# Attention over an adjacency matrix: the last row tile is scored beside the weighing of its second predecessor

**Trace summary.** How to read it: one execution, slowest core, us unless ns; L and a number is a source line. 1 busy time by engine, 2 the same in 40 slices (tenths; PEclk the granted TensorE clock), 3 DMA queues, 4 the chain that set the end, 5 groups by cost and what they waited for, 6 DMA issues and landing times.

```text
span 745.6 us, 11541 instructions
## 1 busy us (share of the span) xinstructions
PE 723.2 (97%) x4240; PEld 403.2 (54%) x4240; DVE 407.5 (55%) x700; ACT 351.7 (47%) x511; POOL 1.4 (0%) x9
## 2 busy tenths in 40 slices
PE   3899999999999999999999999999999999999996
PEld 2675555555555555555555555555555555555553
DVE  5776555546555455555455545555555465555543
ACT  4677554333555533345554333455543335555342
POOL 0000000000000000000000000000000000000000
PEclk9999999999999999999999999999999999999999
DMA  9616989888888788887988787888877788885457
GB/s 314 238 69 170 241 202 214 208 171 213 219 224 221 208 210 189 184 219 209 234 209 208 201 187 196 220 213 231 212 211 191 177 209 220 223 222 116 83 118 125
DMA packets 285120, 147.82 MB, mean 198 GB/s; under 512 B 267952, under 2 KB 281008, under 8 KB 281008
## 3 DMA queue, kind: packets, MB, share of 16 engines
q1 hardware_dynamic: 284560, 147.09, 78.9%
q10 hardware_dynamic: 544, 0.52, 0.3%
HBM read 76.28 MB, written 4.19 MB: 108 GB/s over the span
## 4 chain that ended last, share of the span: by engine, by line
PE 91%; DVE 4%; ACT 3%; DMA 2%; issue 0%; DVEq 0%; ACTq 0%
PE ps_s L324 43%; PE ps_o L340 29%; PE ps_o L342 15%; PE ps_g L306 3%; PE ps_o L296 1%; DVE v_hl L538 1%; DMA parts_t<-parts 1%; DVE ht_lo L531 1%; DMA prob<-in_x_dram 1%; DVE bn L511 1%; ACT prob L400 1%; ACT prob L472 1%; ACT ht_hi L412 1%; PE ps_s L269 1%; DVE prob L564 0%; ACT parts L480 0%
## 5 line engine op out<-in xcount | busy, mean ns | idle before, releaser
L340 PE MATMUL ps_o<-v_hl,parts_t 128*128 128x512 f16 x1024 | 346.0, 379 | 2.5 <-DMA parts_t<-parts 2.5
L342 PE MATMUL ps_o<-v_hl,parts_t 128*128 128x256 f16 x1024 | 279.1, 273 | 0.0
L570 DVE TENSOR_TENSOR parts<-prob,parts 128x1024 f16<-128x1024 f32 x128 | 156.8, 1225 | 158.3 <-ACT parts L480 158.3
L564 DVE CUSTOM_DVE_ANT_0 prob<-ps_s,prob,p_max 128x1024 f32<-128x1024 f32 x96 | 123.0, 1282 | 145.5 <-PE ps_s L324 145.5
L324 PE MATMUL ps_s<-ht_hi,g_hi 128*128 128x512 f16 x512 | 194.1, 379 | 1.1 <-DVE ht_lo L531 1.1
L324 PE MATMUL ps_s<-ht_lo,g_hi 128*128 128x512 f16 x512 | 194.0, 379 | 0.0
L324 PE MATMUL ps_s<-ht_hi,g_lo 128*128 128x512 f16 x512 | 194.0, 379 | 0.0
L466 ACT ACTIVATE exp_bias<-p_max,neg_exp_scale 128x1 f32<-128x1 f32 x32 | 9.4, 294 | 347.1 <-DVE p_max L564 347.1
L340 PEld LDWEIGHTS ps_o<-v_hl,parts_t 128*128 128x128 f16 x1024 | 100.2, 98 | 120.4 <-DMA parts_t<-parts 3.3
L472 ACT ACTIVATE prob<-prob,exp_bias,exp_scale 128x1024 f32<-128x1024 f32 x128 | 158.7, 1240 | 1.1
L480 ACT CAST parts<-prob 128x1024 f16<-128x1024 f32 x128 | 133.8, 1045 | 6.2
(11 more groups left out here) (71 smaller groups left out, 275.0 us busy)
## 6 DMA issues: line engine op xcount, KB each, us to landing
prob<-in_adj_dram SPq DMA_DIRECT2D x32, 2048.0 KB, 7.9
prob<-in_x_dram SPq DMA_DIRECT2D x8, 512.0 KB, 11.0
x_out<-in_x_dram SPq DMA_DIRECT2D x32, 128.0 KB, 2.1
out_dram<-x_out SPq DMA_DIRECT2D x32, 128.0 KB, 2.4
parts_t<-parts SPq DMA_TRANSPOSE x128, 4.5
w_in<-in_L_gnn_W_Q_dram ACTq DMA_DIRECT2D x1, 256.0 KB, 5.1
w_in<-in_L_gnn_W_V_dram SPq DMA_DIRECT2D x1, 256.0 KB, 5.9
w_in<-in_L_gnn_W_K_dram ACTq DMA_DIRECT2D x1, 256.0 KB, 6.4
```

Source lines behind the costliest of these rows:

```text
L340: nc.tensor.matmul(ps_o[:, j % 2, :], parts_t[:, q, 0, col, :], v_hl[:, m, :], start=(m == 0), stop=False)
L342: last = nc.tensor.matmul(ps_o[:, j % 2, 0:D], parts_t[:, q, 1, col, :], v_hl[:, m, 0:D], start=False, stop=(m == TILES - 1))
L564: nc.vector.tensor_tensor_reduce(out=v, in0=ps_s[:, q % 2, :], in1=v, scale=1.0, scalar=start, op0=ALU.mult, op1=ALU.max, accum_out=p_max[ ...
L570: nc.vector.tensor_tensor(parts[:, q, 1, :], prob[:, j % ABUFS, q * PAIR:(q + 1) * PAIR], parts[:, q, 0, :], ALU.subtract).then_inc(low_do ...
```

**Timings so far.**

| | before |
|---|---|
| time, median of 3 | 746.89 us |
| profiled execution | 747.37 us |
| its span | 745.6 us |
| PE busy | 723.2 us (97%) |
| DVE busy | 407.5 us (55%) |
| ACT busy | 351.7 us (47%) |
| chain that ended last, by engine | PE 91%, DVE 4%, ACT 3%, DMA 2% |

**Reference program.**

```python
def reference(x, adj, W_Q, W_K, W_V):          # x 4096 x 256, adj 4096 x 4096, W 256 x 256, float32
    H = jnp.maximum(_layernorm(x, axis=-1), 0.0)
    HQ = H @ W_Q
    HK = H @ W_K
    scores = jnp.einsum('nd,md->nm', HQ, HK) * adj / sqrt(256)
    attn = jax.nn.softmax(scores, axis=1)
    return x + attn @ (H @ W_V)
```

**Modification.** It acts on the last four tiles alone (j = 0 to 3 with `last` true, tiles 28 to 31), but for the sums. Beside the weighing of tile 28 the seventh score chunk of tile 30 is added; beside the first weighing chunk of tile 29 come the eighth chunk of tile 30 and the first of tile 31, and then one score chunk of tile 31 before each further weighing chunk of tile 29. No scores are left beside the weighing of tiles 30 and 31. VectorE's scaling of the last pair of tile 31 moves ahead of the result of tile 29. The sums of the exponentials have a place for each of four tiles instead of two.

```diff
-        p_sum = sb("p_sum", [P, 2, PAIRS])
+        p_sum = sb("p_sum", [P, UNROLL, PAIRS])
...
+            def scores_beside(i, j, r, last):
+
+                if last and j == UNROLL - 4 and r == CH - 1:
+                    score_chunk(i, j + 2, CH - 3)
+                    score_chunk(i, j + 2, CH - 2)
+                elif last and j == UNROLL - 3:
+                    if r == 0:
+                        score_chunk(i, j + 1, CH - 1)
+                    score_chunk(i, j + 2, r)
+                elif last and j > UNROLL - 3:
+                    return
+                elif r < CH - LEAD:
+                    score_chunk(i, j + 1, r + LEAD)
+                else:
+                    score_chunk(i, j + 2, r + LEAD - CH)
+
             def tile_turn(i, j, last):
                 for r in range(CH):
-                    if r < CH - LEAD:
-                        if there(j + 1, last):
-                            score_chunk(i, j + 1, r + LEAD)
-                    elif there(j + 2, last):
-                        score_chunk(i, j + 2, r + LEAD - CH)
+                    scores_beside(i, j, r, last)
...
-                                     accum_out=p_sum[:, j % 2, q:q + 1]).then_inc(exp_done, 1)
+                                     accum_out=p_sum[:, j % UNROLL, q:q + 1]).then_inc(exp_done, 1)
...
-                nc.vector.reduce_sum(p_tot[:, b:b + 1], p_sum[:, b, :], AX_X).then_inc(o_chain, 1)
+                nc.vector.reduce_sum(p_tot[:, b:b + 1], p_sum[:, j % UNROLL, :], AX_X).then_inc(o_chain, 1)
...
             def tile_turn(i, j, last):
                 if there(j + 1, last):
-                    scale_pair(i, j + 1, 3)
+                    if not (last and j == UNROLL - 2):
+                        scale_pair(i, j + 1, 3)
...
                     if there(j + 2, last):
                         scale_pair(i, j + 2, 1)
                         scale_pair(i, j + 2, 2)
+                        if last and j == UNROLL - 3:
+                            scale_pair(i, j + 2, 3)
                 result(i, j)
```

**After the run.** About level: a run takes 0.17% less time than it did.

The changed kernel takes 745.9 us (median of 12 runs, 744.8 to 746.3) against 746.96 us in the same comparison: ratio 0.9983, 95% interval 0.9975 to 0.9991, so 0.7 to 1.9 us faster. The forecast was 744.7 us.

A forecast was written before the change was run, and what follows sets the result against it. TensorE was taken to bound the kernel where the change acts, waiting only in the tail. The sum: 746.89 - 2.5 (both transpose waits closed) + 0.3 (given back) = 744.7 us, range 743.8 to 746.5.

The forecast's parts named there:

- The main cause of the gain: Tail, TensorE's two waits for the last tile's transposes: both close as its last score chunk ends 2.6 us sooner, gaining 2.5 us.
- the cap: Tail: the gain cannot exceed TensorE's 2.5 us of waits for transposes, since nothing else of its work shrinks.
- That the matmuls take the same time and no new wait arises in the turns of tiles 28 and 29: TensorE: no matmul added or removed; score buffers come free about 1.4 us before they are wanted in the turn before.
- the term for what comes back: SyncE in the tail: tile 29's store lands just when the split is ready, second transpose has no slack; 0.3 us given back.
- The rival named in the forecast: SyncE: tile 29's store held up, all four last transposes shift some 4 us, about 748.4 us; slower by over 0.2%: 0.05.
- The distance of 14.3 us from the last score to the landing of the second transpose: Last tile: measured in the kernel before; weighing wants that transpose at 14.3 us too, so its wait closes without slack.

**Why the forecast had the direction right and twice the gain.**

The forecast was 744.7 us, 2.2 us less; measured were 745.9 us, 1.06 us less (0.7 to 1.9).

**The main cause of the gain** is that TensorE waits less in the tail for the transposes of the last tile: 1.0 us in one wait instead of 2.5 us in two. Bringing the last score chunk forward past two weighing chunks of 1.30 us closed the wait for the first transpose (0.9 us) and cut that for the second from 1.6 to 1.0 us. With the last score brought forward past one of the two only, the first wait was closed too and the second was 1.4 us. In TensorE's work nothing else moved: from the first weighing matmul to the last the kernel takes 665.2 us instead of 666.8, and 664.2 and 664.3 without the waits. So the cap, that no more than the 2.5 us of waiting could be gained, was right in the traces: with 172 idle instructions more in TensorE's program the changed kernel had no wait left at all and took 744.62 us, 2.4 us less than the kernel before it was compared with (747.01).

**That the matmuls take the same time and no new wait arises in the turns of tiles 28 and 29** was right: TensorE has no other wait from 690 us on than the one for a transpose of the last tile.

**The step that failed is the term for what comes back**, put at 0.3 us because the store of tile 29 was to have landed just when the first split of the last tile was ready, 5.5 us after the last score. It measured 1.0 us: the second transpose landed 15.28 us after the last score, not 14.3. The timetable of SyncE was off in two places. Issuing the last transpose of tile 30 kept SyncE busy for 1.93 us (719.13 to 721.06), the result of tile 29 was ready no sooner, and the store went out at 721.11; SyncE found it landed 5.87 us after the last score instead of 5.5. And then the residual's load is issued ahead of the transpose, which the sum left out: another 0.44 us (723.64 to 724.08). The split too was ready only 5.88 us after the last score (723.65), as VectorE began the last pair 0.4 us late; but with 40 idle instructions more in VectorE's program that lateness was gone, and the transpose still left at 6.31 us. The first transpose thus left 6.31 us after the last score instead of 5.54 and took 4.6 us to land instead of 4.4; the second landed 4.4 us behind it, as before the change. With the residual's load and the wait for the store put behind the transposes the second transpose landed at 14.65 us, the wait was 0.4 us and the kernel took 744.47 us. With the last score brought forward by one weighing chunk only, SyncE was through in time, the second transpose landed at 14.33 us, and the kernel took 745.64 us: the second chunk brought nothing that a median shows.

**The rival named in the forecast**, that the transpose ahead holds the store of tile 29 up and the store all transposes of the last tile, by some 4 us, came in part. SyncE's order did hold them up, by 0.8 us; but the store was not slower for the transpose (2.5 us to landing in both kernels), and over half of the 0.8 us is the residual's load.

**The distance of 14.3 us from the last score to the landing of the second transpose was taken as given**, and it has a removable part. A load of TensorE's instructions stops the DMA traffic for some 1.3 us while the second transpose is under way (0 to 10 GB/s), and that transpose takes 6.4 to 6.9 us from issue to landing. With TensorE's program lengthened by 172 idle instructions from tile 28 on the load fell in the window from 713 to 716 us, the slowest transpose from 718 us on took 4.9 us, and TensorE's wait for the second transpose vanished in both kernels: 744.62 us for the changed one (745.9 without them) and 745.64 us for the kernel before (747.01). The 1.0 us of waiting left in the changed kernel therefore hangs on both: without the instruction load it is 0.0, without the residual's load and the wait for the store ahead of the transposes 0.4 us.

**Of the size**, 1.5 us of waiting went and 1.2 us of span. The changed execution reached its first weighing 0.4 us later than the one before (75.4 against 75.0), ahead of all that was changed. So of the 1.1 us that the gain fell short of the forecast, the trace accounts for 0.7 us by the wait (1.0 instead of 0.3); for the rest it has only this difference of the start, in one execution of each.

Open is why the instruction load comes where it does. It moves with TensorE's program when that is lengthened, but in the kernels where it was left in place it comes close ahead of the landing of the second transpose, also when that lands 0.6 us sooner: in the kernel before and the four others that kept it, the packet of the load starts 2.4 to 2.5 us after the first transpose has landed and 2.0 us before the second does. Whether it queues behind that transpose was not tried.

**What to carry to other kernels.**

When work is brought forward past other work, redo the timetable of every engine for the new order, the issuing engine's too: add up what SyncE spends on each issue (1.9 us for such a transpose here) and each wait for a landing, since an order that was free with 4 us to spare can be in the way when the same items meet. Where one of several equal DMAs takes half as long again as the others, look in its window for an instruction load before the distance is taken as a constant. And read a change of a microsecond from the waits in the trace, as the start of an execution alone varies by that much.

**What the runs showed of the hardware that was not expected.**

- One 16 KB load of TensorE's instructions (queue q8) brings the DMA transposes of the core almost to a stop for about 1.3 us: 0 to 10 GB/s instead of some 215. The transpose under way landed after 6.4 to 6.9 us, the same one without the load after at most 4.9 us. The load ahead of this one met a transpose as well: in the kernel before it is in the window from 704 to 707 us, and the transpose under way took 5.1 us instead of 4.3, but TensorE waited for none there. The queue is TensorE's: 172 instructions more on TensorE moved the load from the window of 731 us to that of 713, and 40 more on VectorE left it at 730. The Trainium skill, Runtime: NRT & Kernel Launch, section Instruction fetch mechanics, says that instruction memory is refilled in blocks of 16 KiB over the sequencer's own DMA queue, and that the cost of crossing into a new block is mostly hidden. The traces agree on the block (0.02 MB in one packet); hidden it was from TensorE's instruction stream, which from 690 us on has no wait but those for transposes, but not from the DMA transposes that it waited for.
- VectorE's start can be late by 0.37 us at one place of its program: 0.50 to 0.51 us after its input in three kernels with the changed order, 0.13 us when 40 instructions were put ahead. An instruction load of queue q14 is in the window of 717 or 718 us in those three and in none after 700 us with the 40 ahead; that the two belong together was not shown, and VectorE does not wait for the load itself, whose packet starts 0.6 us after VectorE has (718.9 against 718.27 in the changed kernel).
- Issuing a DMA transpose of 128 x 2048 fp16 took SyncE 1.7 to 2.3 us at most places from 680 us on, and 3.6 to 3.7 us where the still stretch fell into it; a store of 128 KB took 1.0 us and a load of 128 KB 0.34 us where nothing was queued ahead of them.
